# Graph layers on one core: the edges ordered by target in one block, beside the scatters by source

## The chip, the cores and the metric

The kernel runs on one core of a Trainium2 chip, in one launch. The metric is the time of that launch on the device, in microseconds (us). All times below are of the chip: runs of the whole kernel, and one execution taken by the profiler, from which the rows come.

## The reference

A graph of 3125 nodes with 128 features and 50000 edges (source, target, one of eight types) goes through four stages, each added to its input and normalized over the features. The first is four layers of graph attention with four heads of 32 features, the nodes themselves added as edges. The others are a relational layer (mean over the edges by source, with one weight for each type), a mean of neighbours with two weights, and a mean over the edges by target. Cut to what matters here:

```python
def gat_conv(x, src, dst, W, a_src, a_dst, bias):
    h = (x @ W).reshape(n, H, C)
    alpha_src = jnp.einsum('nhc,hc->nh', h, a_src)
    alpha_dst = jnp.einsum('nhc,hc->nh', h, a_dst)
    e = jax.nn.leaky_relu(alpha_src[src] + alpha_dst[dst], NEG_SLOPE)
    emax = jax.ops.segment_max(e, dst, num_segments=n)
    ...
    ex = jnp.exp(e - emax[dst])
    denom = jax.ops.segment_sum(ex, dst, num_segments=n)
    msg = h[src] * (ex / denom[dst])[:, :, None]
    return jax.ops.segment_sum(msg, dst, num_segments=n).reshape(n, H * C) + bias
...
x1 = jax.nn.relu(gat_conv(x, src, dst, W1, as1, ad1, b1))      # and so x2, x3, x4
...
msg = ew[:, None] * h[edge_type, col]                           # relational: gathered by target, summed by source
agg = jax.ops.segment_sum(msg, row, num_segments=n)
```

## The kernel before

The sums over edges are done in chunks of 128 edges that all belong to one group of 125 nodes. So the kernel first has to order the edges twice on the chip: by source (for the relational layer and the mean of neighbours) and by target (for attention and the last layer). The 50000 edges lie as 125 partitions of 400 columns.

The program is a row of blocks. In a block every engine has a program of its own, and the next block begins only when all engines have ended. In order: `constants`; `read_edges` (SP loads the edges and stores zeros over the table `by_source`, and the block waits for these stores; DVE splits the numbers into group and place); `place`, four blocks that rank the edges by source in 16 half turns (the sums, with `group_points` on POOL beside them; the starts; the ranks, in which POOL prepares two products for each half turn, PE adds up and DVE picks; the rows); `target_rows` and a block that stores the groups' list.

Then comes the order by target. `rank_in_columns` works through 100 quads of columns with DVE, ACT and PE, and beside it POOL issues the first 150 of 300 scatters into `by_source` (`scatter`, L196 in the rows: one column, 125 pairs of 8 bytes). `segment_starts` makes 25 running sums on DVE. `rank_all` looks every edge up in them, in 50 turns. `permute` puts node numbers in their slots through products of one-hot matrices that DVE makes two for each column, in 50 turns of eight columns, and beside it POOL issues the other 150 scatters and waits for all of them to land.

After that: `load_attention` and `prepare_attention` (weights), `transposed_lists` (lists for the segments, on DVE and PE), the load of x into `y`, and four times `attention_layer`. In a layer, nine trios of groups are turned and multiplied by the weights, stored into `table`, and the scores are cut in three parts (`scores_in_parts`). Then POOL gathers 440 columns of rows from `table` into 28 buffers of eight (`sweep_gpsimd`, L1168) and issues 25 of the late scatters, while DVE and PE look the scores up, make the weights and sweep over the gathered rows. The gathers of a layer wait for its table, and a buffer's next gather waits for its sweep.

PE, DVE, ACT, POOL and SP are the names of the engines in the rows: TensorE, VectorE, ScalarE, GpSimd and SyncE. POOL issues the indirect transfers itself, one instruction each; SP issues the plain ones in order. A line number in the rows can be that of a helper.

Of the kernel before, what the change touches and what calls it, by code (L numbers as in the profile page):

```python
# [134 lines left out]
def place_and_group(k, dve, slot, place, group):  # L135

    nc, ch = k.nc, k.dve_step
    ch(dve, nc.vector.tensor_scalar(place, slot, 1.0 / G, -0.48, ALU.mult, ALU.add))
    ch(dve, nc.vector.tensor_scalar(place, place, ROUND, -ROUND, ALU.add, ALU.add))
    ch(dve, nc.vector.scalar_tensor_tensor(group, place, -float(G), slot, ALU.mult, ALU.add))  # L140


def read_edges(k, src, dst, kind):

    nc = k.nc
    with nc.Block() as block:
        @block.sync
        def _(sp):
            sp.dma_start(k.raw[:, 0, :], src.rearrange("(p c) -> p c", p=LP)).then_inc(k.loaded.sem, 16)
# [29 lines left out]
def target_rows(k):  # L179

    nc = k.nc
    with nc.Block() as block:
        @block.vector
        def _(dve):
            ch = k.dve_step
            ch(dve, nc.vector.scalar_tensor_tensor(k.t0[0:LP, 0:CE], k.lane[0:LP, 0:CE], float(KS),
                                                   k.chunk[0:LP, 0:CE], ALU.mult, ALU.add))
            ch(dve, nc.vector.tensor_copy(k.row_of[:, :], k.t0[0:LP, 0:CE]))
            ch(dve, nc.vector.tensor_copy(k.late_row[:, :], k.row_of[:, EARLY:]))
            ch(dve, nc.vector.tensor_copy(k.late_pair[:, :, :], k.pair[:, EARLY:, :]))  # L190
# [10 lines left out]
def place(k, parts, cols, digits, width, padded, chunks, group_row, beside):  # L201
# [62 lines left out]
    with nc.Block() as block:  # L264
        @block.vector
# [72 lines left out]
    with nc.Block() as block:  # L338
        @block.vector
        def _(dve):  # L340
# [11 lines left out]
            for h in range(2):  # L352
                pick(dve, turns - 1, h)

# [46 lines left out]
def group_points(k, pool):  # L401
# [11 lines left out]
    for at, to in ((8.0, a), (16.0, b), (24.0, c)):  # L413
        ch(pool, nc.gpsimd.tensor_scalar(to, g, at, None, ALU.is_ge))
# [21 lines left out]


def rank_in_columns(k):


    nc = k.nc

# [1526 lines left out]
```

## Time and profile before

| what | value |
|---|---|
| median of three runs | 5545.4 us (5541.36 to 5545.81) |
| the profiled execution: its time | 5546.38 us |
| the profiled execution: its span | 5544.7 us |
| busy in the span: POOL | 3525.3 us (64%) |
| busy in the span: PE, DVE, ACT | 2662.4, 2464.3, 425.3 us |

The span is the stretch from the first to the last instruction of the profiled execution; 1.7 us of its time lie around it. Shares of busy time are means over stages in which different engines work, so they tell little here: what counts is which engine ends each block, and when the gathers of the first layer begin.

### The profile page before, as it was taken

Reading aid. Unit: us, or ns where it says so; the run is one execution under the profiler, and the core shown is the slowest. Engines: PE = TensorE matmul, PEld = TensorE weight load, DVE = VectorE, ACT = ScalarE, POOL = GpSimd, SP = SyncE. Lnnn points to the kernel's source line nnn. Section 1 sums busy time; section 2 is a strip of 40 time slices with the busy share of each in tenths; the row PEclk is TensorE's granted clock in tenths of the full one; section 3 lists DMA queues with packets and bytes.
Section 4 is the critical chain, followed back from the end, with each engine's and each line's share of the span. In section 5 each row is a group of like instructions: output and inputs, shape, how many; then the busy total and the mean of one; then the engine's idle time right before and its main releaser. Section 6 shows DMA issues by size and latency. Waiting matters only on the chain. (4 is left out here: it accounts for less than half of the span.)

```text
span 5544.7 us, 65061 instructions
## 1 busy us (share of the span) xinstructions
PE 2662.4 (48%) x20860; PEld 2425.8 (44%) x20861; DVE 2464.3 (44%) x3609; ACT 425.3 (8%) x753; POOL 3525.3 (64%) x3514
## 2 busy tenths in 40 slices
PE   4702553645354643645445542356662333446664
PEld 2601213644353543635444542146661333346664
DVE  6639994873168622874258622411114111321113
ACT  1700000011000210011000210000000000100001
POOL 6740572777767776777767776047772777357772
PEclk9855775677566966678566865655555555655555
DMA  0000002411243113511233112221111111211111
GB/s 8 3 1 0 2 2 75 123 48 53 42 116 83 53 53 54 137 50 54 52 91 100 52 53 33 74 71 53 53 53 30 53 53 53 28 47 53 53 53 28
DMA packets 159367, 290.23 MB, mean 52 GB/s; under 512 B 64458, under 2 KB 90024, under 8 KB 158914
## 3 DMA queue, kind: packets, MB, share of 16 engines
q0 software_dynamic: 109824, 199.76, 17.2%
q1 hardware_dynamic: 49340, 87.69, 4.4%
q8 instruction: 136, 2.23, 0.2%
q14 instruction: 67, 0.55, 0.0%
HBM read 261.73 MB, written 25.06 MB: 52 GB/s over the span
## 5 line engine op out<-in xcount | busy, mean ns | idle before, releaser
L1168 POOL DMA_INDIRECT held<-table,tsrc x1760 | 1744.5, 991 | 689.0 <-issue 534.2
L1223 PE MATMUL ps<-rows_of,member 128*125 128x128 f32 x2544 | 854.6, 468 | 672.3 <-DMA rows_of<-table,sdst 332.1
L1223 PEld LDWEIGHTS ps<-rows_of,member 128*125 128x125 f32 x2544 | 638.7, 328 | 697.7 <-issue 697.7
L1223 PE MATMUL ps<-held,member 128*125 128x128 f32 x3520 | 599.9, 339 | 652.9 <-DVE held L1201 489.2
L1223 PEld LDWEIGHTS ps<-held,member 128*125 128x125 f32 x3520 | 549.1, 245 | 674.6 <-issue 674.6
L1168 POOL DMA_INDIRECT rows_of<-table_rel,skind x416 | 392.5, 944 | 341.6 <-ACTq L1263 215.1
L196 POOL DMA_INDIRECT by_source<-pair,row_of x300 | 374.8, 1249 | 345.4 <-ACTq L699 230.0
L1511 PE MATMUL ps<-scores_src,y 125*128 125x100 bf16 x5376 | 441.8, 250 | 278.7 <-DVE y L1456 278.7
L1168 POOL DMA_INDIRECT rows_of<-table,tsrc x440 | 415.1, 943 | 247.6 <-issue 133.8
L1201 DVE TENSOR_TENSOR held<-held,ps 128x1024 f32<-128x1024 f32 (+2 forms) x228 | 269.0, 1180 | 623.9 <-DMA held<-table,tsrc 623.9
L1195 DVE TENSOR_TENSOR member<-sloc,ps 128x1000 f32<-128x1000 f16 (+1 forms) x108 | 124.9, 1158 | 922.0 <-PE ps L1226 462.4
L1168 POOL DMA_INDIRECT rows_of<-table,sdst x416 | 392.5, 944 | 216.6 <-issue 126.5
L1511 PEld LDWEIGHTS ps<-scores_src,y 125*128 125x128 bf16 x5376 | 398.8, 120 | 292.9 <-issue 292.9
L1226 PEld LDWEIGHTS ps<-one,member 128*125 128x125 f32 x1712 | 468.5, 334 | 0.0
L1226 PE MATMUL ps<-one,member 128*125 128x1 f32 x1712 | 361.4, 280 | 0.0
L1513 PE MATMUL ps<-scores_own,y 125*128 x1792 | 349.5, 198 | 0.0
L1195 DVE TENSOR_TENSOR member<-tloc,ps 128x1000 f32<-128x1000 f16 (+2 forms) x228 | 263.9, 1157 | 185.1 <-PE ps L1232 183.9
L1243 ACT CAST member<-member 128x1000 bf16<-128x1000 f32 (+2 forms) x228 | 227.1, 996 | 1158.0 <-DVE member L1195 1158.0
L1195 DVE TENSOR_TENSOR member<-tself_last,ps 128x1000 f32<-128x1000 f16 (+2 forms) x57 | 66.0, 1160 | 487.9 <-PE ps L1226 487.9
L1513 PEld LDWEIGHTS ps<-scores_own,y 125*128 125x128 bf16 x1792 | 231.1, 129 | 0.0
L1470 DVE TENSOR_TENSOR share<-ps,member 128x1600 f32<-128x1600 f32 x112 | 204.4, 1825 | 11.9
L1478 DVE TENSOR_REDUCE score<-share 128x1600 f32 (+1 forms) x112 | 202.6, 1809 | 0.0
(385 smaller groups left out, 3478.7 us busy)
## 6 DMA issues: line engine op xcount, KB each, us to landing
h<-place_list SPq DMA_DIRECT2D x112, 500.0 KB
held<-table,tsrc POOLq DMA_INDIRECT x1760, 2.5
table_rel<-stage SPq DMA_DIRECT2D x50, 250.0 KB
rows_of<-table,tsrc POOLq DMA_INDIRECT x440, 2.5
rows_of<-table_rel,skind POOLq DMA_INDIRECT x416, 2.5
rows_of<-table,sdst POOLq DMA_INDIRECT x416, 2.5
table<-h SPq DMA_DIRECT2D x32, 187.5 KB
by_source<-pair,row_of POOLq DMA_INDIRECT x300, 2.6
```

The costliest lines, as they stand in the source:

```text
L196: k.nc.gpsimd.indirect_dma_start(k.by_source, bass.IndirectOffsetOnAxis(ap=rows[:, c:c + 1], axis=0), pairs[:, c, :], None).then_inc(k.sca ...
L1168: nc.gpsimd.indirect_dma_start(rows[n % slots][:, b * D:(b + 1) * D], None, table, bass.IndirectOffsetOnAxis(ap=index[:, i + b:i + b + 1], ...
L1195: nc.vector.tensor_tensor(k.member[n % 2][:, 0:size, :], col(label[:, i], L), row(digits, size), ALU.is_equal).then_inc(k.marks_ready.sem, 1)
L1201: nc.vector.tensor_tensor(x, x, col(k.ps[:, at:at + size * HEADS], C), ALU.mult).then_inc(k.weighed.sem, 1)
L1223: last = nc.tensor.matmul(k.ps[0:L, bass.ds(to_acc[b], D)], one, rows[n % slots][:, b * D:(b + 1) * D], start=False, stop=False, skip_grou ...
L1226: last = nc.tensor.matmul(k.ps[0:L, bass.ds(to_sum[b], 1)], one, k.one32[:, 0:1], start=False, stop=False, skip_group_check=True)
L1243: nc.scalar.copy(k.member16[n % 2][:, 0:size, :], k.member[n % 2][:, 0:size, :]).then_inc(k.halved.sem, 1)
L1470: nc.vector.tensor_tensor(k.candidates.rearrange("p b (e g) -> p b e g", e=HEADS), got[:, :, 0:G * HEADS].rearrange("p b (e g) -> p b e g" ...
L1478: nc.vector.tensor_reduce(k.score_src[:, chunks, :], k.candidates.rearrange("p b (e g) -> p b e g", e=HEADS), AX.X, ALU.add).then_inc(k.lo ...
L1511: nc.tensor.matmul(k.ps[:, to:to + G * HEADS], hot, k.scores_src[:, n, :], start=(n == 0), stop=(n == 2))
L1513: last = nc.tensor.matmul(k.ps[:, to + G * HEADS:to + G * HEADS + 3 * HEADS], hot, k.scores_own[:, bass.ds(at[b], 3 * HEADS)], start=True, ...
```

## The change

The four blocks for the order by target, `target_rows` and the store of the list become one block, `order_targets`: DVE, ACT and PE go through the same steps one after the other, and POOL issues all 300 scatters beside them as soon as the row numbers are known. Within it, the running sums are kept in half precision as a high part that ACT copies out and a remainder that DVE subtracts, in pieces of four groups; the lookup takes the group marks that the ranks already made; in the permutation the one-hots of the lanes no longer carry the value (the chunks' do), and ACT makes five of eight of them as Relu(1 - square) while DVE makes three in one instruction.

The loads of the weights and of x move into `read_edges`, ahead of the stores of zeros. `group_points` is split, its second part and the weights' head masks (`heads_apart`) going to POOL in the second block of `place`. The first product of layer 0 (turning, multiplying, storing the table, scores) is made in the third block of `place`: one step on PE behind each half turn, copies on ACT, stores on SP, scores on DVE behind the loop. The lists of `transposed_lists` move into the block of layer 0, where POOL starts its gathers after three small instructions. The diff, cut to its core:

```diff
+            for to, what in first_loads(k, p):
+                sp.dma_start(to, what).then_inc(k.weights_in.sem, 16)
...
+def target_rows(k, dve):
+
+    nc, ch = k.nc, k.dve_step
+    ch(dve, nc.vector.scalar_tensor_tensor(k.t0[0:LP, 0:CE], k.lane[0:LP, 0:CE], float(KS), k.chunk[0:LP, 0:CE],
+                                           ALU.mult, ALU.add))
+    ch(dve, nc.vector.tensor_copy(k.row_of[:, :], k.t0[0:LP, 0:CE]))
+    dve.sem_inc(k.rows_known.sem, 1)
+    ch(dve, nc.vector.tensor_copy(k.late_row[:, :], k.row_of[:, EARLY:]))
+    ch(dve, nc.vector.tensor_copy(k.late_pair[:, :, :], k.pair[:, EARLY:, :]))
...
     with nc.Block() as block:
+        @block.gpsimd
+        def _(pool):
+            between(pool)
...
+            dve.wait_ge(k.marks_free.sem, k.marks_free.at(2 * turns + 2))
+            dve.wait_ge(k.taken.sem, k.taken.at(TRIOS))
+            scores_in_parts(k, k.h_first, k.scores_first, lambda ins: k.dve_step(dve, ins))
+
+        @block.sync
+        def _(sp):
+            first_sync(k, sp)
+
+        @block.scalar
+        def _(act):
+            first_scalar(k, act)
...
-            with pe.Fori(0, turns) as t:
+            for t in range(turns):
                 for h in range(2):
-                    pe.wait_ge(k.dve_done.sem, 2 * t + (k.dve_done.base + h + 1))
-                    pe.wait_ge(k.marks_ready.sem, 2 * t + (k.marks_ready.base + h + 1))
-                    pe.wait_ge(k.pool_done.sem, 2 * pool_steps * t + (k.pool_done.base + pool_steps * (h + 1)))
+                    pe.wait_ge(k.dve_done.sem, k.dve_done.at(2 * t + h + 1))
+                    pe.wait_ge(k.marks_ready.sem, k.marks_ready.at(2 * t + h + 1))
+                    pe.wait_ge(k.pool_done.sem, k.pool_done.at(pool_steps * (2 * t + h + 1)))
                     for n in range(2):
...
                     last.then_inc(k.pe_done.sem, 1)
+                    first_tensor(k, pe, 2 * t + h)
+    first_over(k)
...
+    def scan(n):
+        at = k.running[n % 2]
+        groups = range(G)[piece(n)]
+        nc.vector.tensor_copy(at[:, 0:len(groups), 0], k.many[:, piece(n)])
+        for b, g in enumerate(groups):
+            last = nc.vector.tensor_tensor_scan(at[:, b, 1:CE + 1], k.ones[0:L, 0:CE], k.met[:, g, :],
+                                                k.many[:, g:g + 1], ALU.mult, ALU.add)
+        last.then_inc(k.scanned.sem, 1)
+
+    def rest(n):
+        g = piece(n)
+        dve.wait_ge(k.rounded.sem, k.rounded.at(n + 1))
+        ch(dve, nc.vector.tensor_tensor(k.met[:, g, :], k.running[n % 2][:, 0:g.stop - g.start, 0:CE], k.met_high[:, g, :], ALU.subtract))
...
+def starts_scalar(k, act):
+
+    for n in range(PIECES):
+        g = piece(n)
+        act.wait_ge(k.scanned.sem, k.scanned.at(n + 1))
+        k.nc.scalar.copy(k.met_high[:, g, :], k.running[n % 2][:, 0:g.stop - g.start, 0:CE]).then_inc(k.rounded.sem, 1)
...
+    for t in range(TURNS):
+        c = slice(B * t, B * (t + 1))
+        if t >= 2:
+            dve.wait_ge(k.look_step.sem, k.look_step.at(t - 1))
+        dve.wait_ge(k.looked.sem, k.looked.at(t + 1))
+        picked = k.picked[t % 2][0:LP, 0:B * 2 * G]
+        nc.vector.tensor_tensor(picked.rearrange("p (b n g) -> p b n g", n=2, g=G),
+                                found_bank(k, t).rearrange("p (b n g) -> p b n g", n=2, g=G),
+                                k.in_group[:, c, :].unsqueeze(2).broadcast_to([LP, B, 2, G]),
+                                ALU.mult).then_inc(k.seen.sem, 1)
+        dve.wait_ge(k.seen.sem, k.seen.at(t + 1))
+        nc.vector.tensor_reduce(k.pos[0:LP, c], picked.rearrange("p (b x) -> p b x", b=B), AX.X,
+                                ALU.add).then_inc(k.look_step.sem, 1)
...
+    for t in range(TURNS):
+        if t >= 2:
+            dve.wait_ge(k.marks_free.sem, k.marks_free.at(t - 1))
+        nc.vector.tensor_tensor(k.to_lane[t % 2][0:LP, SQUARED:, :], col(k.lane[0:LP, B * t + SQUARED:B * (t + 1)], P),
+                                row(k.count16[0:LP, 0:P], B - SQUARED), ALU.is_equal)
+        for b in range(B):
+            c = slice(B * t + b, B * t + b + 1)
+            last = chunks(k.to_chunk[t % 2][0:LP, b, :], LP, k.chunk[0:LP, c], k.va[:, c])
...
+    act.wait_ge(k.placed.sem, k.placed.at(1))
+    for t in range(TURNS):
+        for b in range(SQUARED):
+            c = slice(B * t + b, B * t + b + 1)
+            last = nc.scalar.activation(k.squares[:, b, :], k.count16[0:LP, 0:P], ACT.Square, bias=k.t0[0:LP, c])
+        last.then_inc(k.squared.sem, 1)
+        act.wait_ge(k.squared.sem, k.squared.at(2 * t + 1))
+        if t >= 2:
+            act.wait_ge(k.marks_free.sem, k.marks_free.at(t - 1))
+        nc.scalar.activation(flat(k.to_lane[t % 2][0:LP, 0:SQUARED, :]), flat(k.squares), ACT.Relu,
+                             bias=k.ones[0:LP, 0:1], scale=-1.0).then_inc(k.squared.sem, 1)
...
-            scatter(k, pool, k.row_of, k.pair, 0, EARLY // 2)
+            pool.wait_ge(k.rows_known.sem, k.rows_known.at(1))
+            scatter(k, pool, k.row_of, k.pair, 0, EARLY)
+
+            pool.wait_ge(k.scattered.sem, k.scattered.at(16 * EARLY))
...
+            target_rows(k, dve)
+            rank_vector(k, dve)
+            starts_vector(k, dve)
+            look_vector(k, dve)
+            permute_vector(k, dve)
...
+            rank_scalar(k, act)
+            starts_scalar(k, act)
+            permute_scalar(k, act)
...
+            rank_tensor(k, pe)
+            starts_tensor(k, pe)
+            look_tensor(k, pe)
+            permute_tensor(k, pe)
...
+    place(k, LP, CMID, G, 26, True, KS, k.sgroup, lambda pool: group_points(k, pool, 0),
+          lambda pool: (group_points(k, pool, 1), heads_apart(k, pool)))
+    order_targets(k)
...
+    ch(pool, nc.gpsimd.affine_select(out=k.own, in_=k.ones[:, 0:HEADS], compare_op=ALU.is_ge, fill=0.0,
+                                     base=0, pattern=[[-C, HEADS]], channel_multiplier=1))
+    ch(pool, nc.gpsimd.affine_select(out=k.own, in_=k.own, compare_op=ALU.is_ge, fill=0.0, base=C - 1,
+                                     pattern=[[C, HEADS]], channel_multiplier=-1))
+    pool.wait_ge(k.weights_in.sem, k.weights_in.at(16 * LOADS))
+    for i in range(4):
+        for n in range(2):
+            last = nc.gpsimd.tensor_scalar(k.a_wide[:, i, n, :], k.own, k.a_col[:, 2 * i + n:2 * i + n + 1], None,
+                                           ALU.mult)
+    ch(pool, last)
...
+    if 2 <= step < 2 + TRIOS:
+        if step < 1 + TRIOS:
+            turn(step - 1)
+        multiply(step - 2)
...
+    def take(q):
+        act.wait_ge(k.multiplied.sem, k.multiplied.at(q + 1))
+        nc.scalar.copy(flat(k.h_first[:, trio(q), :]),
+                       first_result(k, q)[:, 0:WIDE * trio_size(q)]).then_inc(k.taken.sem, 1)
+
+    lift(0)
+    for q in range(TRIOS):
+        if q + 1 < TRIOS:
+            lift(q + 1)
+        take(q)
...
+    for q in range(TRIOS):
+        sp.wait_ge(k.taken.sem, k.taken.at(q + 1))
+        sp.dma_start(table[:, trio(q), :], k.h_first[:, trio(q), 0:D]).then_inc(k.stored.sem, 16)
+    sp.wait_ge(k.stored.sem, k.stored.at(16 * TRIOS))
...
-            pool.wait_ge(k.stored.sem, k.stored.at(16 * TRIOS))
+            if i:
+                pool.wait_ge(k.stored.sem, k.stored.at(16 * TRIOS))
+            else:
+                lists_gpsimd(k, pool)
             sweep_gpsimd(k, pool, k.held, k.table, k.tsrc, blocks)
...
+            else:
+                lists_sync(k, sp)
...
+            else:
+                lists_vector(k, dve)
+                dve.sem_inc(k.scored.sem, 1)
```

## Rows read from the trace of the kernel before

**Rows 1.** windows: us from:to, length, busy us (instructions) by engine, PEclk, DMA share, GB/s

```profile
54.60:65.70 11.10, 1.78 (x4) 0.23 (x4) 7.26 (x20) 0.00 (x0) 0.00 (x0) 1.00 0.00 0
65.70:120.00 54.30, 30.19 (x96) 19.26 (x96) 45.20 (x48) 0.00 (x0) 49.06 (x32) 1.00 0.00 0
241.00:366.00 125.00, 0.01 (x1) 0.00 (x0) 0.00 (x0) 0.00 (x0) 94.52 (x80) 0.51 0.08 1
366.00:513.00 147.00, 3.23 (x10) 1.39 (x10) 137.36 (x175) 0.00 (x0) 0.00 (x0) 0.50 0.00 0
592.00:806.00 214.00, 112.53 (x403) 41.04 (x404) 212.34 (x805) 0.00 (x0) 166.62 (x131) 0.79 0.08 2
857.00:884.00 27.00, 5.42 (x23) 3.69 (x23) 20.77 (x42) 0.00 (x0) 0.39 (x2) 0.50 0.03 9
924.00:1166.00 242.00, 123.42 (x1853) 116.50 (x1853) 197.57 (x193) 2.00 (x2) 188.03 (x178) 0.63 0.41 107
```

**Rows 2.** timeline of POOL: start us, us, engine, line, operation; idle before in brackets

```profile
126.77 1.42 POOL L196 DMA_INDIRECT by_source<-pair,row_of  x1 [11.52 <-SPq L452]
...
834.29 1.18 POOL L196 DMA_INDIRECT by_source<-pair,row_of  x1 [0.30 <-issue]
...
924.03 1.04 POOL L1168 DMA_INDIRECT held<-table,tsrc  x1 [66.38 <-DMA table<-h]
...
1492.83 0.94 POOL L1168 DMA_INDIRECT held<-table,tsrc  x1 [0.30 <-issue]
```

**Rows 3.** groups by line, 120 to 845 us: count, then busy us, mean ns, idle before

```profile
L196 POOL DMA_INDIRECT by_source<-pair,row_of x300 | 374.8, 1249 | 345.4 <-ACTq L699 230.0 <-issue 104.0 <-SPq L452 11.5
...
L588 DVE TENSOR_TENSOR_SCAN picked<-ones,many,met 125x400 f32<-125x400 f32 x25 | 26.3, 1052 | 0.9
...
L663 DVE TENSOR_TENSOR picked<-ps,picks 125x400 f32<-125x400 f32 x50 | 28.7, 575 | 2.5 <-PE ps L649 0.8
...
L697 DVE TENSOR_SCALAR place_rows<-count,chunk 125x448 f16<-125x448 f16 x400 | 154.3, 386 | 0.0
...
L491 ACT ACTIVATE earlier<-ps,minus 125x500 f16<-125x500 f32 x100 | 76.0, 760 | 4.0 <-PE ps L523 4.0
```

**Rows 4.** timeline of SP, 0 to 925 us: DMA issues

```profile
7.32 1.93 SPq L154 DMA_DIRECT2D by_source<-zeros  x4
...
840.02 0.36 SPq L809 DMA_DIRECT2D bias_gat<-in_L_gnn_b_dram  x1
...
847.05 0.43 SPq L809 DMA_DIRECT2D a_col<-in_L_gnn_ad_dram  x1
```

**Rows 5.** waits of SP: us in total, times, longest

```profile
SPq L805 <- DMA y<-in_x_dram: 17.0, 1, 17.0
```

**Rows 6.** timeline of all engines, 0 to 120 us: the blocks of place

```profile
19.84 5.01 POOL L414 TENSOR_SCALAR place_rows<-dst_group 125x400 f32<-125x400 f32 x3 [14.13 <-SPq L228]
...
40.18 1.67 POOL L427 TENSOR_SCALAR place_rows<-place_rows 125x400 f32<-125x400 f32 x1
...
40.27 1.28 ACT L258 ACT_TABLE_LOAD   x1 [1.10 <-PE ps L249]
...
51.80 2.67 POOL L435 CAST point<-place_rows 125x400 f16<-125x400 f32 x3
...
63.45 1.57 DVE L302 TENSOR_SCALAR sgroup<-t 1x416 int32<-1x416 f32 x4
...
66.19 49.06 POOL L363 TENSOR_TENSOR begins<-begins,ident 128x650 f16<-128x650 f32 x32 [11.71 <-PEq L369]
```

**Rows 7.** timeline of PE and DVE: the first product and its scores

```profile
905.02 0.83 PE L1403 MATMUL ps<-ident,y 125*128 125x125 f32 x3
...
907.01 0.83 PE L1403 MATMUL ps<-ident,y 125*128 125x125 f32 x3
...
914.58 0.26 DVE L1616 COPY small_scores<-h 125x100 f32<-125x100 f32 x1
...
918.29 0.26 DVE L1149 TENSOR_TENSOR scores_own<-small_scores,scores_own 125x100 bf16<-125x100 f32 x1
```

More of the change, by code:

```diff
@@ L198, in scatter, with place @@
             None).then_inc(k.scattered.sem, 16)
-def place(k, parts, cols, digits, width, padded, chunks, group_row, beside):
+def place(k, parts, cols, digits, width, padded, chunks, group_row, beside, between):
     nc = k.nc
@@ new lines, in rank_scalar, with lift, sift @@
+def rank_scalar(k, act):
+    nc = k.nc
+    def lift(t):
+        act.wait_ge(k.turned.sem, k.turned.at(t + 1))
+        nc.scalar.copy(flat(k.place_rows[:, QUAD * t:QUAD * (t + 1), :]), turned_bank(k, t)).then_inc(k.lifted.sem, 1)
+    def sift(t):
+        act.wait_ge(k.matched.sem, k.matched.at(t + 1))
+        if t >= 2:
+            act.wait_ge(k.summed.sem, k.summed.at(t - 1))
+        nc.scalar.activation(k.earlier[t % 2][:, :], matched_bank(k, t), ACT.Relu,
+                             bias=k.minus[0:LP, :]).then_inc(k.sifted.sem, 1)
+    lift(0)
+    for t in range(QUADS):
+        if t + 1 < QUADS:
+            lift(t + 1)
+        sift(t)
@@ L526, in add @@
-            def add(t):
-                pe.wait_ge(k.sifted.sem, k.sifted.at(t + 1))
-                for j in range(QUAD):
-                    c = 3072 + QUAD * t + j
-                    last = nc.tensor.matmul(k.ps[0:LP, c:c + 1], k.earlier[t % 2][:, LP * j:LP * (j + 1)],
-                                            k.ones16[0:LP, 0:1], start=True, stop=True)
-                last.then_inc(k.summed.sem, 1)
-            turn(0)
-            for t in range(QUADS):
-                if t + 1 < QUADS:
-                    turn(t + 1)
-                match(t)
-                if t:
-                    add(t - 1)
@@ L759, in order_edges @@
[L759 to L776 removed]
+    k.dve_done.base += 4
@@ L1039, in transposed_lists @@
-    k.stored.base += 32
-    k.dve_done.base += 8
-    k.pe_done.base += 5
-    k.pool_done.base += 2
+    ch = k.dve_step
+    small = [k.small[0:ROWS, n:n + 1] for n in range(5)]
+    ch(dve, nc.vector.memset(k.one32[:, :], 1.0))
+    dve.sem_inc(k.listed.sem, 1)
+    dve.wait_ge(k.spread.sem, k.spread.at(1))
+    ch(dve, nc.vector.tensor_copy(k.place_row, k.ps[0:ROWS, 512:1024]))
+    dve.sem_inc(k.listed.sem, 1)
+    one = k.ones_again[0:ROWS, 0:RL]
+    ch(dve, nc.vector.tensor_scalar(k.begun, marked, 0.0, None, ALU.is_gt))
@@ new lines, in lists_vector @@
+    ch(dve, nc.vector.tensor_reduce(small[2], k.begun, AX.X, ALU.max))
+    ch(dve, nc.vector.tensor_copy(small[3], k.filled[:, RL - 1:RL]))
+    dve.wait_ge(k.spread.sem, k.spread.at(2))
+    ch(dve, nc.vector.tensor_copy(last[:, RL - 1:RL], k.ps[0:ROWS, 1536:1537]))
+    ch(dve, nc.vector.tensor_reduce(small[0], first[:, :], AX.X, ALU.max))
+    ch(dve, nc.vector.tensor_reduce(small[1], last, AX.X, ALU.max))
+    dve.sem_inc(k.listed.sem, 1)
+    ch(dve, nc.vector.tensor_tensor_scan(k.begun, one, k.begun, 0.0, ALU.mult, ALU.max))
@@ L1045 @@
+    ch(dve, nc.vector.tensor_scalar(k.m_seen_b[:, :], k.m_seen_b[:, :], -BIG, None, ALU.mult))
+    has = [k.ps[0:HEADS, 2048 + P * n:2048 + P * n + ROWS] for n in range(2)]
+    ch(dve, nc.vector.tensor_scalar(k.row_mask[:, 0, :], has[0], -BIG, None, ALU.mult))
+    ch(dve, nc.vector.tensor_scalar(k.row_mask[:, 1, :], has[1], -BIG, None, ALU.mult))
+    ch(dve, nc.vector.tensor_scalar(k.row_mask[:, 2, :], has[0], -1.0, 1.0, ALU.mult, ALU.add))
 TILES = 5
```

984 lines of the change are left out of this document (483 added, 501 removed).

## The prediction

> **What bounds the kernel now.** I read the windows by stage first [rows 1], then POOL's timeline [rows 2], then the groups by line [rows 3]. The span of the profiled run is 5544.7 us, its time 5546.38 us, the median of the three runs 5545.4 us; I sum against 5546.38 and take off 1.0 us at the end.
>
> The whole program is a chain of blocks, and each ends only when its slowest engine has ended. What the reader is to see in the windows is that the ordering stage has two workers who take turns instead of working side by side. From 241 to 366 us DVE is busy for 0.00 us while POOL issues 80 scatters; from 366 to 513 us DVE is busy for 137 of 147 us while POOL has no instruction [rows 1]. POOL's timeline gives the same from the other side: its first scatter starts at 126.77, its last at 834.29 us [rows 2], and of these 708 us the 300 scatters need only 374.8 us of busy time plus 104.0 us of "issue" idle, 478.8 us together; 230.0 us are one wait for the block that starts the second half [rows 3].
>
> Behind the ordering come loads, weights, lists, the load of x and the first product, and POOL is idle in all of it: its first gather of layer 0 starts at 924.03 us. From there on layer 0 is POOL's: 440 gathers from 924.03 to 1492.83 us are 1.296 us each without a stall [rows 2], and 25 scatters follow. So what counts is **when POOL starts its first gather**; whatever follows it moves with it as a whole.
>
> **The change, part by part.** I follow POOL's chain from the start, and give each term as a shift against before.
>
> *Loads moved into the first block.* SP now issues 17 loads ahead of the four stores of zeros (7.32 us before [rows 4]). Sixteen of them took SP from 840.02 to 847.48 us, the load of x 0.3 us more (estimate), so the zeros are issued some 7.8 us later, behind x, which took SP 17.0 us of waiting [rows 5]. All are in SP's one queue. If the zeros are served behind x, they land at about 7.3 + 7.5 + 17.3 + 1.5 = 33.6 us, and the block, which waits for them, ends then instead of ahead of the 19.84 us at which the next block began [rows 6]: +14.0 us. If they pass x, next to nothing is lost. Bounds 0 and +15.5; I take +14.0, since both go through one queue.
>
> *Points of the groups on POOL.* Before, POOL went on with them to 54.47 us although the sums' last table load began at 40.27 and the sums ended about 42.0. After, the part from 40.18 us on (14.3 us to 54.47 [rows 6]) stands in the second block, with heads_apart behind it (ten instructions on four columns, about 2 us, estimate). DVE now works beside it for 7.3 us [rows 1], and POOL's comparison of 125 x 400 took 1.67 us with DVE active (the one at 40.18 [rows 6]); I add 2.9 us. So the second block is 19.2 us and POOL's. Before, from 42.0 to the first product at 66.19 us were 24.2 us [rows 6]; after, 19.2 and about 1.8 us for two block changes: -3.2 us (bounds -6 and +1). DVE's own chain, which ended at 65.0 us, is hidden in that.
>
> *First product beside the ranks.* In the third block POOL is busy for 49.06 of 54.3 us, 32 times 1.53 us, so each half turn is 3.07 us; PE is busy for 30.19 us, 1.89 us a half turn [rows 1, 6]. PE gets one step of the product in each of eleven half turns. A step of three transposes and three products took 907.01 - 905.02 = 1.99 us early in layer 0 [rows 7]. At that pace PE needs 3.88 us and overruns POOL by 0.81 us in nine steps, +7.3 us; the first two steps, with their waits for ACT, may add 0.7. If PE is granted its higher clock by then, the step fits in: 0. I take the middle, +4.0. Behind the loop DVE makes the scores in parts, from 914.58 to 918.55 us before, +4.0 us with nothing beside it [rows 7]. The stores of the table run beside the later half turns and have landed by then. Sum +8.0 (bounds +4 and +12).
>
> *Blocks joined.* From 120 to 126.77 us three block changes and a store of lists stood ahead of the first scatter [rows 1, 2]; POOL now waits only for the row numbers. I take -3.0 (bounds -4 and 0). The first scatter then starts at 126.8 + 14.0 - 3.2 + 8.0 - 3.0 = 142.6 us.
>
> *300 scatters in one go.* 478.8 us by the measured sum [rows 3]. Bounds from the windows: with DVE idle 125/80 = 1.56 us each, 469 us; beside the permutation 214/131 = 1.63 us each, 490 us [rows 1]. The measured mix is nearest, as DVE again works beside most of it. The scatters end at 621.4 us; landing and block change were 4.5 us (834.29 + 1.2 to 840.02 [rows 2, 4]); three small POOL instructions stand ahead of the gathers, 1.0 us (estimate; bounds 0.5 and 3). First gather at **626.9 us instead of 924.03: -297.1 us.**
>
> That DVE's chain hides in this has to be shown. From 142 us: ranks 115 us as before (126 to 241 us, with POOL beside); starts, 25 scans of 1.05 us [rows 3] and seven subtractions of 1600 columns at about 1.9 us (estimate), with the reduction and small steps ahead 58 us, where 147 stood; looking up, 50 turns of two instructions of 0.575 us [rows 3], 61 us; the permutation, 50 turns of one comparison and eight instructions of at most 0.386 us [rows 3], 3.0 us a turn, 150 us; ends and tail 28 us. In all some 413 us, 66 less than POOL. So the sharing of one-hots with ACT, the cheaper starts and the shorter lookup cost and gain nothing of their own: they make room beside the scatters.
>
> *Lists behind the first gathers.* They took DVE at most 27 us [rows 1]. POOL has 28 buffers of eight gathers: 224 x 1.296 = 290 us before it must wait. Before, the sweep began 242 us after the first gather [rows 1]; the lists add some 20 us net of the wait for the places' first load: 262 to 270 us. The margin of about 20 us covers it, and layer 0 stays POOL's.
>
> Sum: 5546.38 - 297.1 = 5249.3, less 1.0: **5248 us**.
>
> One rule of the Trainium skill speaks against putting DVE beside the scatters. Beside the permutation a scatter is 1.63 us, beside an idle DVE 1.56 [rows 1]. "DMA: Bandwidth & Descriptors", section "SWDGE vs HWDGE vs iDMA", says that GpSimd writes its descriptor rings in SBUF state from which DVE locks it out in a two-port mode. By that rule alone the overlap could go as far as the slower rival below, 5661 us; the trace agrees in sign and holds its price to 490 - 469 = 21 us.
>
> **Rivals.**
> - *Start-up is cheaper*: zeros pass x and PE's steps fit in. 14 + 4 us less, minus some 2 us for their later issue: 5232. For it: PE's share is 30 of 54 us; against it: one queue.
> - *ACT bounds the permutation.* Each turn of ACT is five squares and one Relu, about 2.5 us (a Relu of 500 columns is 0.76 us [rows 3]), within DVE's 3.0. If changing between the two functions loads a table each time, two loads of 1.28 us [rows 6] come on top: 5.1 us a turn, 255 us for 150, DVE's chain 518 us, 39 more than POOL: 5287. Against it: Copy and Relu alternate through the ranks at 0.76 us with no load among them. "ScalarE: Activation LUTs", section "Table sets: the hidden batching unit", counts relu and copy among the functions that fill every set and does not name Square there; no row of before shows Square.
> - *Layer 0 waits for buffers*: lists, lookup or weights come over 20 us later than summed. Each further microsecond costs one; 20 over give 5268. Against it: the margin above.
> - *Slower: the scatters do not run beside DVE*, because DVE's denser stream shuts POOL out. It decides from the point where a scatter takes (478.8 + 297)/300 = 2.59 us; with the two in turn, 413 + 479 us, the first gather comes at about 1040 us and the time is 5661. Against it: 131 scatters in 214 us beside a DVE busy for 212 us [rows 1]. This is also the case in which the change doesn't do what it says.
>
> **How the numbers follow.** Forecast 0.72 (its own range, the bounds added up, 5216 to 5272), cheaper start 0.12, ACT 0.08, buffers 0.05, slower 0.02, and 0.01 for no difference. A measurement of this kernel can tell about 0.2%, 11 us, from no change. The range takes in the bounds and ACT's case: 5215 to 5290. Faster 0.97, same 0.01, slower 0.02.
>
> **What would show it.** Right: one unbroken run of 300 scatters, about 479 us, DVE done some 60 us ahead of its end; the first block ending near 34 us; half turns of the third block between 3.1 and 3.9 us; the first gather near 627 us, then 440 gathers at 1.30 us each with no stall. Wrong: table loads in the permutation, DVE's last instruction of the block behind the last scatter, a scatter of over 1.7 us, or gathers that wait for the sweep.

## The result, and the profile after

| kernel | median, us | runs | ratio to the kernel before, with its interval |
|---|---|---|---|
| before | 5545.6 | 5541.36 to 5546.72 | |
| after | 5254.43 | 5252.84 to 5255.25 | 0.9476 (0.946 to 0.9492) |

The change takes 291 us off; the forecast was 5248 us. The profiled execution of after took 5255.25 us, its span is 5253.4 us.

The start-up first. These are SP's DMA issues (start us, us, engine, line, operation), then its wait at the block's end (us in total, times, longest), and POOL's first step of the block of sums, in the kernel after:

```profile
7.33 0.36 SPq L147 DMA_DIRECT2D bias_gat<-in_L_gnn_b_dram  x1
...
15.12 0.33 SPq L147 DMA_DIRECT2D place_rows<-in_x_dram  x1
15.50 15.27 SPq L149 DMA_DIRECT2D by_source<-zeros  x4
```

```profile
SPq L138 <- DMA by_source<-zeros: 3.3, 1, 3.3
```

```profile
34.49 5.00 POOL L424 TENSOR_SCALAR place_rows<-dst_group 125x400 f32<-125x400 f32 x3 [28.76 <-SPq L220]
```

Before, the four stores took SP 1.93 us and the next block began at 19.84 [rows 4, 6]. Now the stores stand behind x, their issue alone is drawn out to 15.27 us, and the block begins at 34.49: 14.65 us lost, as the price of loads that are needed only later.

Windows of the second and third block of `place` (from:to, length, busy us and instructions of PE, PEld, DVE, ACT, POOL, then PEclk, DMA share, GB/s):

```profile
57.03:74.10 17.07, 1.78 (x4) 0.24 (x4) 11.68 (x20) 0.00 (x0) 15.70 (x25) 1.00 0.00 0
74.90:128.80 53.90, 34.14 (x183) 28.39 (x183) 45.06 (x48) 9.26 (x23) 49.05 (x32) 0.84 0.11 30
```

POOL fills the second block (15.70 of 17.07 us). In the third PE has 183 matmuls instead of 96, and the stage still ends 53.9 us after POOL's first step, almost as before (54.3 in a window that begins 0.5 us ahead of that step [rows 1, 6]): the first product found a place that cost next to nothing.

How it fitted in, the timelines of PE and POOL show: two steps of the ranks' matmuls, POOL's one wait for PE, and the windows ahead of 87.8 us and behind it.

```profile
86.04 0.48 PE L385 MATMUL ps<-begins,before 125*125 125x325 f16 x1
86.31 0.75 PE L389 MATMUL ps<-begins,ones 128*125 128x325 f16 x2
...
88.31 0.30 PE L385 MATMUL ps<-begins,before 125*125 125x325 f16 x1
88.45 0.44 PE L389 MATMUL ps<-begins,ones 128*125 128x325 f16 x2
```

```profile
87.25 37.12 POOL L370 TENSOR_TENSOR begins<-begins,ident 128x650 f16<-128x650 f32 x24 [0.40 <-PE ps L389]
```

```profile
78.80:87.70 8.90, 8.89 (x37) 7.98 (x38) 6.18 (x7) 1.43 (x6) 8.50 (x7) 1.00 0.01 2
87.80:111.60 23.80, 15.84 (x117) 14.27 (x116) 20.76 (x24) 7.75 (x17) 23.80 (x16) 1.00 0.23 64
112.70:128.80 16.10, 9.28 (x30) 5.96 (x30) 14.31 (x16) 0.00 (x0) 11.67 (x8) 0.50 0.00 1
```

From 78.8 us on PE is busy without a break (8.89 of 8.90 us), and POOL waits for it once, for 0.40 us. At about 87.8 us the same two matmuls go from 0.75 to 0.44 us: TensorE has gone from the lower of its two levels (1.2 GHz) to the higher (2.4 GHz), and PE has room again (busy for 15.84 of 23.80 us). From 112.7 us, with the product's last step done at 110.8, they take 0.75 us again and PEclk reads 0.50. The PEclk of 1.00 in the first of these windows does not tell the level, since it stands ahead of the first change that the trace records; nor does the 1.00 of this stage in the kernel before [rows 1], whose matmuls are as long as at the lower level (503 and 479 ns in the mean). There the durations have to be read.

POOL's timeline of the scatters and the first gather:

```profile
136.70 1.41 POOL L188 DMA_INDIRECT by_source<-pair,row_of  x1 [12.33 <-DVEq L180]
...
618.51 1.19 POOL L188 DMA_INDIRECT by_source<-pair,row_of  x1 [0.30 <-issue]
...
624.92 1.04 POOL L1350 DMA_INDIRECT held<-table,tsrc  x1 [0.17 <-issue]
```

300 scatters in one row, 136.7 to 619.7 us, 483.0 us. The first gather of layer 0 comes at 624.92 instead of 924.03 [rows 2], 299.1 us earlier. DVE's last instruction of that block, in DVE's timeline:

```profile
543.34 0.62 DVE L778 COPY mark<-ps 128x448 f32<-128x448 f32 x1
```

So DVE's chain, 137 to 544 us, ends 76 us ahead of the last scatter. Within it the permutation, 358 to 518 us, by line (operation, tiles, count, then busy us, mean ns, idle before):

```profile
L749 DVE TENSOR_SCALAR place_rows<-count,ranks,va 125x448 f16<-125x448 f16 x400 | 139.3, 416 | 0.0
L754 DVE TENSOR_TENSOR place_rows<-ranks,count 125x384 f16<-125x384 f32 x50 | 27.4, 548 | 0.3 <-PE ps L809 0.2
```

```profile
L789 ACT ACTIVATE place_rows<-count,ranks 125x128 f16<-125x128 f16 x250 | 78.5, 389 | 61.5 <-DVEq L720 59.8
L794 ACT ACTIVATE place_rows<-place_rows,ones 125x640 f16<-125x640 f16 x50 | 41.4, 827 | 34.3 <-PE ps L809 34.3
```

DVE waits 0.3 us in 50 turns. ACT goes between 250 squares and 50 Relus with no table load among them, and waits for PE to free its buffer (34.3 us): it has room.

### The profile page after: what moved, and what is told of

Its sections match the earlier page's. It is cut to its first block and busy times, and to the rows that moved or that the text cites. A ratio compares the mean times of both kernels' runs of the same rounds, so it can differ in the third digit from the quotient of the medians.

```text
span 5253.4 us, 64807 instructions
## 1 busy us (share of the span) xinstructions
PE 2629.4 (50%) x20860; PEld 2418.3 (46%) x20861; DVE 2302.9 (44%) x3069; ACT 557.7 (11%) x1074; POOL 3533.0 (67%) x3522
## 5 line engine op out<-in xcount | busy, mean ns | idle before, releaser
L188 POOL DMA_INDIRECT by_source<-pair,row_of x300 | 376.8, 1256 | 118.5 <-issue 106.2
```

The source lines that it names most:

```text
L188: k.nc.gpsimd.indirect_dma_start(k.by_source, bass.IndirectOffsetOnAxis(ap=rows[:, c:c + 1], axis=0), pairs[:, c, :], None).then_inc(k.sca ...
```

## The experiments

The kernel after is the base of each edit except the repeat of the kernel before. Times stand as a ratio to the kernel before on the same chip, since that one's median was 5541 to 5549 us on different chips; terms of a few us are read from the profiles, stage by stage.

### The stores of zeros first

```diff
+            for n in range(4):
+                sp.dma_start(k.by_source.rearrange("(p c) v -> p (c v)", p=P)[:, n * KS // 2:(n + 1) * KS // 2],
+                             k.zeros[:, 0:KS].bitcast(F32)).then_inc(k.stored.sem, 16)
             for to, what in first_loads(k, p):
                 sp.dma_start(to, what).then_inc(k.weights_in.sem, 16)
-            for n in range(4):
...
```

> The four stores of zeros are issued ahead of the 17 loads of weights and x instead of behind them. Theory (the stores' transfers wait behind x's load, which the block does not need): the block of sums begins at about 20 us instead of 34.5, everything behind it moves by that, -14 us, 5240 us. Rival (the loads then come too late for the product made beside the ranks): the first product's steps on TensorE wait for them, and 0 to 14 us of the gain go again. Rival (the stores are slow by themselves): 0.

Measured: 5248.2 us, ratio 0.9453 (0.9435 to 0.9471). SP's issues and POOL's first step in this kernel:

```profile
7.33 1.99 SPq L147 DMA_DIRECT2D by_source<-zeros  x4
...
17.05 0.33 SPq L150 DMA_DIRECT2D place_rows<-in_x_dram  x1
```

```profile
20.19 5.00 POOL L424 TENSOR_SCALAR place_rows<-dst_group 125x400 f32<-125x400 f32 x3 [14.46 <-SPq L220]
```

The stores take 1.99 us again and the block of sums begins 14.3 us earlier; the first scatter comes at 122.4 instead of 136.7 us, so nothing waited for the later loads. The wait was the stores' place behind the loads in SP's row, and it is paid in full; which of the 17 loads held them up was not taken apart. The first gather gained 12.2 us, since these 300 scatters took 485.1 us, and the median gained 13 to 17 us by the ratios (0.9453 against 0.9476 and, in a repeat shown below, 0.9483).

### VectorE alone in the permutation, and ScalarE with seven

```diff
-        nc.vector.tensor_tensor(k.to_lane[t % 2][0:LP, SQUARED:, :], col(k.lane[0:LP, B * t + SQUARED:B * (t + 1)], P),
-                                row(k.count16[0:LP, 0:P], B - SQUARED), ALU.is_equal)
+        nc.vector.tensor_tensor(k.to_lane[t % 2][0:LP, :, :], col(k.lane[0:LP, B * t:B * (t + 1)], P),
+                                row(k.count16[0:LP, 0:P], B), ALU.is_equal)
...
-            permute_scalar(k, act)
...
-        pe.wait_ge(k.squared.sem, k.squared.at(2 * t + 2))
```

> VectorE makes all eight lane one-hots of a turn of the permutation, ScalarE none. Theory (the 300 scatters on GpSimd set the block's length, VectorE's chain ends 76 us ahead of them): a turn goes from 3.13 us to about 4, the permutation from 157 to about 200 us, the chain ends near 587 us, still ahead of 619.7, and the time stays within 3 us of 5254. Rival (VectorE's chain sets the time, or more work on it slows the scatters in proportion): +30 to +45 us.

```diff
-SQUARED = 5
+SQUARED = 7
```

> ScalarE makes seven lane one-hots of a turn of the permutation instead of five, VectorE one instead of three. Theory (what ScalarE takes over is worth what it frees of the scatters beside VectorE: 11.2 us for five, 2.2 us each): the 300 scatters take about 478.5 instead of 483.0 to 483.5 us, -4 us, 5251 us; ScalarE's turn grows to 3.7 us, the permutation to 185 us, the chain ends near 571, still ahead of the scatters. Rival (only the wide one-hot of VectorE, of eight lanes, held the scatters up): 483 again.

Measured: VectorE alone 5269.08 us, ratio 0.9494 (0.9478 to 0.951), first gather at 636.4 us; seven on ScalarE 5241.45 us, 0.9453 (0.9437 to 0.9469), first gather at 618.6 us.

The chain did what was said: with all eight lanes on DVE the permutation took 205 us and the chain ended at 591, still 40 us ahead of the last scatter. And yet 11.5 us were lost at the first gather: the scatters themselves got slower. (By the ratios the median lost 6 to 10 us, which lies within the intervals, so the loss is read from the profile.) POOL's scatters as a group, in the kernel after, with VectorE alone, with seven on ScalarE, and in the next experiment, where nothing stands beside them:

```profile
L188 POOL DMA_INDIRECT by_source<-pair,row_of x300 | 376.8, 1256 | 118.5 <-issue 106.2 <-DVEq L180 12.3
```

```profile
L188 POOL DMA_INDIRECT by_source<-pair,row_of x300 | 388.0, 1293 | 118.4 <-issue 106.1 <-DVEq L180 12.3
```

```profile
L188 POOL DMA_INDIRECT by_source<-pair,row_of x300 | 370.4, 1235 | 118.4 <-issue 106.1 <-DVEq L180 12.3
```

```profile
L188 POOL DMA_INDIRECT by_source<-pair,row_of x300 | 356.0, 1187 | 512.0 <-DVEq L828 406.6 <-issue 105.4
```

Idle time until issue is the same in all (some 106 us); the mean of one scatter moves, in this order 1256, 1293, 1235 and 1187 ns. From the starts in POOL's timeline, intervals over 3 us left out, a scatter takes 1.491 us with DVE idle. Beside the permutation it takes 1.643 us with eight lanes on DVE (one instruction of 1234 ns a turn), 1.554 with three (548 ns) and 1.495 with one (290 ns). In the starts it takes 1.49 beside the reduction that opens them and 1.92 beside the scans and subtractions (259.7 to 300.6 us), with single scatters of up to 2.86; beside the ranks 1.573; beside the lookups 1.491, as if alone, although DVE is busy in all of them. So the theory that the chain's slack makes DVE's work free was wrong by 11.5 us: it is right of the block's bound and leaves out what DVE takes from the bound. The other theory, +30 to +45 us, was wrong too. With seven lanes the scatters took 476.5 us, 2 less than expected; the permutation took 162 us and the chain ended at 547, where 185 and 571 were expected, with ACT busy for 160 of the 162 us. Of the gain of seven lanes, 6.3 us stand at the first gather; what the median shows beyond them lies in the stages behind it.

### The scatters after VectorE's chain

```diff
-            pool.wait_ge(k.rows_known.sem, k.rows_known.at(1))
+            pool.wait_ge(k.ordered.sem, 1)
...
             permute_vector(k, dve)
+            dve.sem_inc(k.ordered.sem, 1)
```

> GpSimd's 300 scatters wait until VectorE has ended its chain in the same block, so nothing stands beside them. Theory (a scatter costs 1.491 us with VectorE idle, a few of 3.5 us every 60 us; what is above that in 483.0 us comes from VectorE's work beside it): the scatters take 300 x 1.491 and 7 x 2.1, 460 to 464 us; VectorE's chain, without them, as long as before or shorter by up to 20 us (387 to 407), so the first gather comes at about 990 to 1010 instead of 624.9, +365 to +385 us, 5620 to 5640 us. Rival (the scatters are as slow by themselves as beside VectorE): they take 483 us again, +407 us, 5661 us.

Measured: 5624.71 us, ratio 1.014 (1.0119 to 1.016). Scatters from 530.6 to 992.0, 461.4 us; DVE's chain from 136.6 to 530.2, 393.6 us; first gather at 997.2. Side by side they take 483.0 and 407 us. The overlap costs POOL 21.6 us and DVE 13, and moves the first gather 372 us ahead; without it the changed kernel is slower than the kernel before. Seven intervals of about 3.5 us are there with nothing beside the scatters, so they are the stream's own. They go by count and not by time: in every profile of the changed kernel and its variants the slow interval follows the 39th scatter and each 39th behind it, in the kernel before the 39th, 78th and 117th of each half of 150. With nothing beside them the slow ones lie 60 us apart, beside DVE 60 to 68.

### The lists ahead of the first gathers

```diff
                 lists_gpsimd(k, pool)
+                pool.wait_ge(k.scored.sem, k.scored.at(1))
             sweep_gpsimd(k, pool, k.held, k.table, k.tsrc, blocks)
```

> GpSimd waits for the lists by target before the first gather of layer 0. Theory (GpSimd's stream of gathers sets the layer's end, so what stands ahead of the first gather is paid in full): the first gather comes at about 649 instead of 624.9 us, +24 us, 5278 us. Rival (the sweep, which begins 268 us after the first gather, sets the layer's end): 0 to +5 us.

Measured: 5277.87 us, ratio 0.9508 (0.9493 to 0.9524). POOL's timeline:

```profile
626.24 0.29 POOL L1155 TENSOR_SCALAR_AFFINE_SELECT score<-score 128x128 bf16<-128x128 f32 x1
649.64 1.04 POOL L1350 DMA_INDIRECT held<-table,tsrc  x1 [23.11 <-DVEq L1575]
```

23.1 us of wait stand in POOL's stream, and the gathers of the layer took 571.7 us instead of 572.2: the delay is not made up. That part of the change is worth these 23 us of the 24.7 by which the first gather comes later. At the median it is 14 to 18 us by the ratios (0.9508 against 0.9476 and 0.9483); the rest came back in the stages behind, where this kernel's profile has the shortest of the gaps shown further down (112.5 us). That 5277.87 us meets the 5278 expected is therefore partly luck: on this chip the kernel before took 5549 us.

### The first product behind the ranks

```diff
                     last.then_inc(k.pe_done.sem, 1)
-                    first_tensor(k, pe, 2 * t + h)
+            for step in range(2 * turns):
+                first_tensor(k, pe, step)
```

> The first product's steps on TensorE are all put behind the last turn of the ranks, in the same block, instead of one after each turn. Theory A (between the turns they cost nothing): the ranks' last pick still ends about 54 us after GpSimd's first step of that block, and the product adds its own length, +18 to +24 us, 5272 to 5278 us. Theory B (the forecast's +4 us of pinch on TensorE, hidden by something else in the first measurement): the ranks are 4 us shorter, +14 to +20 us. Theory C (the product's work between the turns holds TensorE's clock up, and the ranks gain by it): the ranks' matmuls get as slow as before the change (505 and 380 ns a matmul instead of 399 and 390), and the ranks last longer by up to 4 us.

Measured: 5275.58 us, ratio 0.9508 (0.9491 to 0.9525). Windows of the ranks and of the stretch behind them (columns as above):

```profile
74.90:128.80 53.90, 30.62 (x100) 20.10 (x100) 44.85 (x48) 0.59 (x1) 49.41 (x32) 1.00 0.00 0
128.80:151.00 22.20, 12.81 (x83) 12.14 (x83) 3.96 (x11) 8.00 (x22) 0.00 (x0) 0.86 0.25 73
```

The ranks last as long without the product as with it (POOL's first step at 75.2, DVE's last pick ends at 129.1 us), and the product by itself adds 18.5 us: the first scatter is at 155.2. Theory A holds; theory B's 4 us are not there. (The median alone, 14 to 18 us more by the ratios, would not tell the two apart.) Of theory C the durations are there (491 and 478 ns a matmul without the product, 401 and 390 with it; the 380 ns given there for the kernel before are 479), so without the product the ranks run at the lower level throughout, whatever PEclk reads. But the stage's length does not follow them: but for the 0.40 us shown above, PE is not what the stage waits for.

### Both kernels once more

> The kernel before, once more, for a second profile of its stages behind the first gather (4522.4 us from the first gather of layer 0 to the last gather's end; 4530.4 in the changed kernel, whose code from there on is the same but for the lists by target beside the first gathers). Theory A (that length differs from run to run, by where TensorE's clock is at the lower level between the gathers): it lies anywhere from 4522 to 4533, and the gap ahead of the last stage's gathers (113.7) goes with its granted clock (0.61). Theory B (the change itself costs some 8 us behind the first gather): 4522 within 2.

> The changed kernel, once more, beside the others of this chip. Theory A (run to run): from first gather to last gather's end anywhere from 4522 to 4533. Theory B (the change's own cost): 4530 within 2. The time stays within 5 us of 5254.

Measured: before 5541.18 us, ratio 1.0 (0.999 to 1.0011); after 5255.08 us, 0.9483 (0.9467 to 0.9499). From the first gather to the last gather's end: before 4523.5 us (4522.4 in its first profile), after 4536.7 (4530.4). Neither theory holds as it was put: the repeat of after lies outside 4530 within 2 and outside 4533, that of before agrees with both. The profile of the repeat of after is of its longest run, 5261.27 us, where the other three took 5253.6 to 5255.1. Over the eight profiles that share the changed kernel's late scatters the stretch takes 4524.8 to 4536.7 us, all above the two of before. Taken apart by stage, two things are left. The gathers of layer 0 last 569.7 and 569.3 us before and 571.7 to 573.6 us in all eleven profiles of the changed kernel and its variants: 2 to 4 us that belong to the change. (The step to layer 1 is some 1 us longer in it, the step to layer 2 about as much shorter, and the three steps together are the same.) And two gaps between gathers, where PE turns and multiplies, differ from run to run in the same code. Windows of the gap ahead of the last stage's gathers, in before, after, the repeat of after, zeros first, and lists first:

```profile
4783.80:4897.50 113.70, 30.38 (x168) 24.99 (x169) 62.24 (x73) 20.37 (x102) 0.00 (x0) 0.61 0.09 17
```

```profile
4491.00:4606.40 115.40, 33.03 (x168) 27.60 (x169) 62.48 (x73) 20.40 (x102) 0.04 (x1) 0.59 0.08 16
```

```profile
4493.40:4613.40 120.00, 36.87 (x167) 31.50 (x169) 63.36 (x73) 20.40 (x102) 0.05 (x2) 0.54 0.09 16
```

```profile
4475.80:4596.90 121.10, 37.04 (x167) 31.83 (x169) 63.58 (x73) 20.41 (x102) 0.01 (x1) 0.54 0.08 16
```

```profile
4513.00:4625.50 112.50, 29.35 (x167) 24.48 (x169) 62.03 (x73) 20.41 (x102) 0.01 (x1) 0.62 0.09 17
```

The same work takes 112.5 to 121.1 us, in the order of its granted clock (0.62 down to 0.54, a mixture of the two levels, 1.2 and 2.4 GHz), and PE is busy for 29.4 to 37.1 us of it. All thirteen profiles keep to that order; the second one of before has 116.3 us at 0.57.

### The late scatters dealt out otherwise, and all together

The profile after shows where scatters still stand on the path. Layer 0's end, PE's last matmul of the sweep, POOL's last late scatter, and the next layer's first gather:

```profile
1205.97 0.32 PE L1414 MATMUL ps<-share,member 128*125 128x12 bf16 x2
```

```profile
1233.29 1.19 POOL L188 DMA_INDIRECT by_source<-late_pair,late_row  x1 [0.30 <-issue]
1263.86 0.97 POOL L1350 DMA_INDIRECT held<-table,tsrc  x1 [29.39 <-DMA table<-h]
```

The sweep is done at 1206.3, but the block ends only behind POOL's scatters at 1234.5, and then POOL waits 29.4 us for the table.

```diff
             if i:
+                scatter(k, pool, k.late_row, k.late_pair, (AHEAD + BEHIND) * i - AHEAD, (AHEAD + BEHIND) * i)
                 pool.wait_ge(k.stored.sem, k.stored.at(16 * TRIOS))
...
-            scatter(k, pool, k.late_row, k.late_pair, LATER * i, LATER * (i + 1))
+            scatter(k, pool, k.late_row, k.late_pair, (AHEAD + BEHIND) * i, (AHEAD + BEHIND) * i + BEHIND)
...
+AHEAD, BEHIND = 16, 13
```

> The same 100 late scatters, dealt out otherwise: 13 behind each of the four layers' gathers, and 16 ahead of the wait for the table in layers 1, 2 and 3, where GpSimd waits 29 us. Theory (a layer's block ends when GpSimd's late scatters end, 28 us behind the sweep's last matmul at 1206.3 in layer 0, and the wait for the table hides 16 scatters of 1.49 us): 12 scatters of 1.49 us less, 18 us, at each of four ends, -72 us, 5183 us; from the last gather's end of a layer to the next layer's first gather 49 us instead of 67. Rival (scatters ahead of the wait are paid, because they slow VectorE's and the table's stores or come late themselves): up to 24 us a layer back, 5183 to 5255 us.

> Both: the late scatters dealt out and the stores of zeros first. If the two don't touch each other, -72 and -14 us, 5169 us; the first scatter at 122.4 us as with the zeros alone.

> All three edits that gained by themselves: the stores of zeros first, seven one-hots on ScalarE, the late scatters dealt out. If each is worth beside the others what it was alone (first scatter at 122.2 us, 300 scatters in 476.5, 54 us between the layers' gathers), 6.5 us less than the two of them without ScalarE's seven, 5184.5 - 6.5 = 5178 us, within 5. Rival (the scatters' stalls or the layers' gaps give it back): 5184.

Measured: dealt out 5198.04 us, ratio 0.9381 (0.9366 to 0.9397); with the zeros first 5184.53, 0.9359 (0.9343 to 0.9374); with seven lanes on ScalarE too **5177.27 us, 0.9343 (0.9326 to 0.9359)**, 1.4 parts in a hundred less than the changed kernel. The scatters at layer 0's end, dealt out:

```profile
1216.35 1.19 POOL L188 DMA_INDIRECT by_source<-late_pair,late_row  x1 [0.30 <-issue]
1225.54 1.19 POOL L188 DMA_INDIRECT by_source<-late_pair,late_row  x1 [8.00 <-POOLq L1500]
...
1247.90 1.19 POOL L188 DMA_INDIRECT by_source<-late_pair,late_row  x1 [0.30 <-issue]
1252.28 0.98 POOL L1350 DMA_INDIRECT held<-table,tsrc  x1 [3.19 <-DMA table<-h]
```

57 us of the 72 expected came: the step from layer to layer is 53.5 to 54.2 us and not 49. POOL's own chain is not the reason, neither its 16 scatters nor the 8.0 us in which it stands still between its two groups, for it still waits 3.19 us for the table at the end. It is the table that comes later. DVE's first instruction of the next block and SP's nine stores of the table, in the kernel after and here:

```profile
1240.13 0.47 DVE L1476 TENSOR_REDUCE r<-ps 125x100 f32<-125x300 f32 x1 [35.41 <-PEq L1500]
1245.98 13.96 SPq L1519 DMA_DIRECT2D table<-h  x9
```

```profile
1224.83 0.47 DVE L1476 TENSOR_REDUCE r<-ps 125x100 f32<-125x300 f32 x1 [18.87 <-PEq L1500]
1230.68 16.91 SPq L1520 DMA_DIRECT2D table<-h  x9
```

The next block begins 7.3 us behind the old one's last scatter here, against 5.65; why is not shown. From there to the first gather it is 27.5 us against 23.7, with the stores drawn out to 16.91 us beside POOL's scatters. Over three steps in each profile, that stretch takes 26.4 to 27.5 us with scatters in it and 22.8 to 24.6 without. So the rival, scatters that slow the table's stores, is right for 3 to 4 of the 5 us that a step lacks. The same 15 us are missing with the zeros first, where 5169 us were expected. The two smaller edits add up as expected: 13.5 and 7.3 us at the medians, against 14 and 6.5.

## Why the prediction held, and where its steps were off

By the prediction's steps, forecast against measured:

| step | forecast | measured |
|---|---|---|
| zeros behind the loads | +14.0 us | +14.65 |
| second block: POOL's points and masks | -3.2 | -5.9 |
| first product beside the ranks, PE | +4.0 (0 to +8) | +0.3 |
| scores behind the loop | +4.0 | +4.0 |
| blocks joined | -3.0 | -3.1 |
| first scatter | 142.6 | 136.7 |
| 300 scatters | 478.8 | 483.0 |
| from their end to the first gather | 5.5 | 5.2 |
| DVE's chain beside them | 413 | 407 |
| first gather | 626.9 | 624.9 |
| what comes behind it | moves as a whole | +7.8 in the first pair of profiles |

**The mechanism held.** The order by target hides in the time of 300 scatters, POOL sets the block, and the gathers start some 300 us earlier. The run with the scatters behind the chain shows both halves: the two in turn take 461 and 394 us, and 372 us of that are saved side by side. The slower rival (scatters that do not run beside DVE, 5661 us) falls, and so does the one of ACT's table loads: in the trace there are none in the permutation. Layer 0 did not wait for buffers: its sweep begins 268 us after the first gather, inside the forecast 262 to 270. That the first gather was met within 2 us is partly luck: the first scatter came 5.9 us earlier than forecast, and the scatters took 4.2 us more. DVE's 413 us are near 407 in the same way: the ranks took 106 us for 115, the lookup 54 for 61, the permutation 159 for 150. The upper end of the forecast's own range, 5272, adds up to 5274; nothing hangs on it.

**The first product's +4.0 us was mis-sized.** It was the middle of two cases, PE at its lower level, +7.3 us, and PE at its higher, 0. The 1.99 us of a step, 907.01 less 905.02 [rows 7], are PE's time at the lower level, and soon behind it three steps take 3.06 us. Windows of the kernel before:

```profile
905.02:907.01 1.99, 1.99 (x11) 1.99 (x11) 0.58 (x1) 0.47 (x1) 0.00 (x0) 0.50 0.06 15
908.66:911.72 3.06, 3.06 (x30) 3.06 (x29) 1.75 (x3) 1.42 (x3) 0.00 (x0) 1.00 0.33 88
```

In the changed kernel both cases came, one after the other: the first two steps fell into the lower level, where POOL waited its 0.40 us, and from 87.8 us on the rest fitted in at the higher. The stage grew by 0.3 us, and by as much in the run without the product in it. Whether it would have grown by 7 at the lower level, no run here shows. The bound of 0 was in the range.

**POOL's points were mis-sized by 2.7 us.** DVE's work beside them was to cost 2.9 us, but they took 14.2 us (57.03 to 71.26) against 14.3 before. The masks, 2 us by an estimate that no row of before shows, took 2.8; the block took 17.1 us where 19.2 were forecast.

**DVE beside the scatters** was priced at 1.56 to 1.63 us a scatter from windows that hold the slow intervals too, and came out at 1.61; the term of 478.8 us was 4.2 short of the 483.0 measured. Some 2 of these are a seventh slow interval, which the two halves of 150 did not reach. But "the sharing of one-hots with ACT ... cost and gain nothing of their own" is wrong. With the lanes on DVE alone the chain still ended ahead of the scatters, and the first gather came 11.5 us later. The sign "a scatter of over 1.7 us" was to show the prediction wrong, and there are such, 1.92 us beside the scans and subtractions; the mechanism held all the same, because they fill 41 of the 483 us. The sign belonged on the mean, 1.61.

The rule of the Trainium skill that the prediction cites, by which DVE locks GpSimd out of what it needs to write descriptors, is borne out in sign, though no run shows that this is the cause; the price is 21.6 us, against the 372 of two turns one behind the other. That the rows gave 21 is luck: they were read beside the permutation alone, and the 21.6 are some 5 us beside the ranks, 8 to 9 beside the scans and subtractions and 6 beside the permutation. The Trainium skill's "GPSIMD Engine Reference", section "Specifications", puts the contention more finely: DVE instructions in a two-port mode, or with two SBUF inputs. That agrees with most of the stages' intervals: the lane one-hots, which compare two tiles, and the scans, which read two, slow the scatters (1.643 and 1.92 us), while the lookups, which read their products from PSUM, leave them at 1.491. It does not give the size: in the ranks, comparisons of two tiles fill 84 of 106 us, and a scatter takes only 1.573. Which mode an instruction ran in no run here shows.

**"Whatever follows it moves with it as a whole"**, said of the first gather, is the step that failed: 299.1 us at the first gather became 291.3 at the end, and this is why the forecast was 6.4 us low. 2 to 4 us are the gathers of layer 0, in every profile of the changed kernel and its variants; what makes them slower was not found. About 1 us may be the sweep's later start (an estimate: forty gathers take some 52.7 us ahead of it and 49.9 behind it, and it begins 24 us later than before). The rest is not the lists beside them, since the run with the lists first has no such delay and still 571.7 us. What remains lies within what two gaps of unchanged code vary by, one of them by 8.6 us and with PE's granted clock; with two profiles of before, whether a part of that is also the change's stays open.

## What to carry to other kernels

Work that is hidden behind a stream is free only as far as it does not slow the stream: price it by the stream's interval in each stage, and move off the shared engine first what slows it, even where the chain has slack. A wait at a block's end counts everything that stands in the same row ahead of what is waited for, so put the transfer that the block needs first. And look for the last engine of each block: scatters that fit beside other work in one place were paid in full at the end of four others. Where a step on TensorE is priced from another stage, see first at which of its levels it ran there.

## What the runs showed of the hardware

- An indirect scatter of 125 pairs takes POOL 1.491 us alone and up to 1.92 us in the mean of a stretch beside DVE, by what DVE executes and not by how busy it is: beside lookups 1.491, beside scans and subtractions 1.92. In return DVE's chunk one-hots take 387 ns alone and 416 to 445 beside the scatters.
- Behind every 39th scatter of a stream the interval is some 3.5 us, with DVE idle too; the gathers show none over 3 us.
- Four stores that SP issues in 1.99 us take it 15.27 us when they stand behind 17 loads. Nine stores of a layer's table take it 13.1 to 15.1 us by themselves and 16.2 to 16.9 beside POOL's scatters.
- In the third block of `place` TensorE went to its higher level at 87.8 us, after 8.9 us of unbroken work, and was back at the lower from 112.7, the product's last step having ended at 110.8; without the product it stayed at the lower level there.
- The same products on PE took 112.5 to 121.1 us in different profiles of the same code, with granted clocks from 0.62 to 0.54, the longer the lower the clock.
